# Reordered VectorE additions around a second top-2 routing, and an earlier low-part pass in a weight fold

## What was changed

Two places. In chunk zero of the folding, VectorE makes the low part of the left factor's first piece right after the split of the right factor's first piece, ahead of the second pieces, and TensorE multiplies it with the first half of the right factor before the left factor's second piece. Around the second routing, `c11_out(1)` goes ahead of `hgt_low(0, 1)`, and `c11_out(2)` and `c11_out(3)` stand on either side of `h2_out(1)`; before, `c11_out(3)` came after the comparisons and `count_equal`. The instructions are the same ones.

```diff
             for h, (a, b) in enumerate(m0_cols):
                 dve.wait_ge(m0_in[h], 16)
                 m_split(0, a, b, h + 1)
-            for h, (a, b) in enumerate(s0_cols):
-                s_low(0, a, b, h + 1)
+                if h == 0:
+                    s_low(0, *s0_cols[0], 1)
+            s_low(0, *s0_cols[1], 2)
...
             c11_out(0)
             h2_out(0)
             left_out(0)
+            c11_out(1)
             hgt_low(0, 1)
-            c11_out(1)
+            c11_out(2)
             h2_out(1)
-            c11_out(2)
+            c11_out(3)
             logits2 = found[:, :, LOGITS2:LOGITS2 + E]
...
             left_out(1)
             count_equal(0, TILES)
-            c11_out(3)
             choose(0, TILES)
...
             pe.wait_ge(m_lo_done, 1)
             for b in here:
                 folding(b, 0, False, True, False, False, (0,))
+            pe.wait_ge(s_lo_done, 1)
+            for b in here:
+                folding(b, 0, True, False, False, False, (0,))
             pe.wait_ge(s_hi_done, 2)
...
-            for b in range(KC):
-                pe.wait_ge(s_lo_done, 1 + b * P // S0_CUT)
+            for b in here:
+                folding(b, 0, True, False, False, False, (1,))
+            pe.wait_ge(s_lo_done, 2)
+            for b in later:
                 folding(b, 0, True, False, False, False)
```

## The program it belongs to

```python
def layer1(x):                       # language bias on the router's logits
    base = x @ W.T
    logits = x @ Wr.T + 5.0 * one_hot(language_id)
    gates = softmax over the top 2 of logits, zero elsewhere
    h = einsum('td,erd->ter', x, A)
    return base + 2.0 * einsum('ter,te,eor->to', h, gates, B)

def layer2(y):
    gates = softmax(y @ W_router.T), top 2, normalised
    h = einsum('td,erd->ter', y, lora_A)
    return y @ W_base.T + b_base + 2.0 * einsum('ter,eor,te->to', h, lora_B, gates)

out = x + layer2(layer1(x))
```

## The kernel as it stood

| | before |
|---|---|
| time, median of 3 runs | 72.54 us (72.44 to 72.99) |
| the profiled execution's own time | 72.67 us |
| its span in the trace | 70.9 us |
| PE busy | 66.8 us (94%) |
| DVE (VectorE) busy | 57.2 us (81%) |
| ACT (ScalarE) busy | 29.3 us (41%) |
| POOL (GpSimd) busy | 22.4 us (32%) |
| the chain that ended last, by engine | PE 81%, DVE 8%, DMA 5%, ACT 1% |

### One profiled run, no edit

The page is one execution under the profiler, slowest core; times in us unless marked ns, Lnnn a source line. Parts: engine busy times, 40 slices in busy tenths (PEclk is TensorE's granted clock), DMA queues, the critical chain, the costliest instruction groups (busy, mean ns, idle before and its releaser), DMA issues.

```text
span 70.9 us, 1147 instructions
## 1 busy us (share of the span) xinstructions
PE 66.8 (94%) x414; PEld 64.8 (91%) x414; DVE 57.2 (81%) x135; ACT 29.3 (41%) x54; POOL 22.4 (32%) x21
## 2 busy tenths in 40 slices
PE   5989999999999999999999999999999799999950
PEld 5969999999999999999999999999999699788940
DVE  1066799947589999999999999989899996779760
ACT  0730346516992458998998500190301001400000
POOL 4000000299999997000000000000000006999500
PEclk9999999999999999999999999999999999999999
DMA  0889999996000000000000000000000000009975
GB/s 2 231 304 325 392 414 407 406 386 249 21 0 0 0 0 0 0 9 0 5 0 0 0 0 0 0 0 0 0 0 9 0 0 0 0 5 357 376 273 178
DMA packets 3989, 7.71 MB, mean 109 GB/s; under 512 B 528, under 2 KB 1808, under 8 KB 3984
## 3 DMA queue, kind: packets, MB, share of 16 engines
q1 hardware_dynamic: 3696, 7.31, 27.8%
q10 hardware_dynamic: 288, 0.33, 1.4%
HBM read 5.54 MB, written 2.10 MB: 108 GB/s over the span
## 4 chain that ended last, share of the span: by engine, by line
PE 81%; DVE 8%; DMA 5%; ACT 1%; SPq 1%; issue 1%
PE ps L776 38%; PE ps L717 25%; PE ps L805 15%; DMA wm_f<-s 5%; PE ps L800 2%; DVE x_f L514 2%; DVE found L590 2%; DVE x_lo L582 1%; DVE top L523 1%; ACT x_hi L359 1%; DVE x_f L688 1%; ACT wm_hi L303 1%; SPq L238 1%; DVE x_f L596 0%; DVE below_max L529 0%
## 5 line engine op out<-in xcount | busy, mean ns | idle before, releaser
L284 POOL TENSOR_TENSOR b_lo<-b_f,b_hi 128x512 fp32r<-128x512 f32 x1 | 1.3, 1280 | 31.1 <-DVE turn_f L574 31.1
L776 PE MATMUL ps<-t_hi,wm_hi 128*128 128x392 f32 x24 | 8.3, 345 | 0.0
L776 PE MATMUL ps<-t_lo,wm_hi 128*128 128x392 f32 x24 | 8.2, 341 | 0.0
L776 PE MATMUL ps<-t_hi,wm_lo 128*128 128x392 f32 x24 | 8.2, 341 | 0.0
L274 POOL TENSOR_TENSOR wm_f<-x_f 128x512 f32<-128x512 f32 x2 | 3.6, 1792 | 12.1 <-DMA x_f<-xt 12.1
L717 PE MATMUL ps<-wm_hi 128*128 128x256 f32 (+1 forms) x32 | 6.2, 317 | 0.3 <-ACT wm_hi L303 0.3
L717 PE MATMUL ps<-wm_lo,wm_hi 128*128 128x256 f32 (+1 forms) x32 | 6.2, 315 | 0.0
L717 PE MATMUL ps<-wm_hi,wm_lo 128*128 128x256 f32 (+1 forms) x32 | 5.8, 309 | 0.0
L675 DVE TENSOR_TENSOR x_f<-ps,x_f 128x512 f32<-128x512 f32 x7 | 4.7, 690 | 1.2 <-PE ps L805 1.1
L717 PEld LDWEIGHTS ps<-wm_hi 128*128 128x128 f32 x32 | 5.2, 189 | 0.5 <-ACT wm_hi L303 0.5
L776 PE MATMUL ps<-r_hi,x_hi 128*128 128x392 f32 x16 | 5.5, 341 | 0.0
(11 more groups left out here) (112 smaller groups left out, 185.0 us busy)
## 6 DMA issues: line engine op xcount, KB each, us to landing
x_f<-xt SPq DMA_DIRECT2D x4, 512.0 KB, 9.4
out<-x_f SPq DMA_DIRECT2D x7, 256.0 KB, 2.1
wm_f<-wm SPq DMA_DIRECT2D x3, 580.0 KB, 6.7
c_f<-ar SPq DMA_DIRECT2D x1, 272.0 KB, 9.8
wm_f<-s SPq DMA_DIRECT2D x2, 128.0 KB, 3.1
turn_f<-s_late SPq DMA_DIRECT2D x1, 256.0 KB, 8.0
bias_all<-bias SPq DMA_DIRECT2D x1, 256.0 KB, 10.5
b_f<-b SPq DMA_DIRECT2D x1, 256.0 KB, 10.0
```

The source lines that it names most:

```text
L284: nc.gpsimd.tensor_tensor(b2_lo[:, :], b2_f[:, :], b2_hi[:, :].bitcast(F32), ALU.subtract).then_inc(b2_lo_done, 1)
L776: mm = nc.tensor.matmul(ps[:, bank, 0:SIDE], left(low_x, t, c), right(low_r, c), start=(clears and c == 0 and n == 0), stop=(c == 1 and n ...
```

## Timing with the edit

Run time went down by 0.99%.

Over 17 executions of each kernel the median fell from 72.69 us to 71.87 us; the ratio of the two kernels, worked out from the single executions, is 0.9901, with a 95% interval of 0.9878 to 0.9924, so 0.72 us were saved (0.55 to 0.89 us); the medians lie 0.82 us apart. All ratios here leave out executions more than 1.5% above the fastest of their kernel, which the medians keep. The profiled execution of the new kernel took 71.94 us, its span is 70.1 us instead of 70.9 us.

A forecast was written before the change was run, and what follows sets the result against it. TensorE, 94% busy, was taken to bound the kernel. The hole's 0.64 and chunk zero's 0.25 us sum to 0.89; less about 0.15, 72.54 - 0.74 = 71.8 us, range 71.5 to 72.25.

The forecast's parts named there:

- about even chances to more and to less than 1%: Whole kernel: faster by over 1% had chance 0.5, within 1% 0.47, slower 0.03.
- a hole on TensorE: Ahead of p3(3), which waits for c11_out(3): 0.53 + 0.11 = 0.64 us, which should close.
- VectorE's earlier gates: Second routing: gates come 0.2 to 0.4 us earlier, without c11_out(3) among them, so the turns behind can follow.
- `hgt_low` slipped: Second routing on VectorE: c11_out(1) ahead delays hgt_low by about 0.1 us, within what TensorE still has of p3(0).
- Chunk zero: Two matmuls move into TensorE's 0.31 us idle ahead of the second left piece; 0.25 to 0.30 us saved, 0.25 counted.
- a deduction for waits that did not come: First routing's turns: about 0.15 us taken off for small new waits, as nearly saturated VectorE may not follow TensorE.

## Review

### Why the prediction was right, and where its parts were off

The forecast was 71.8 us, 0.74 us less than before; the median is 71.87 us, and 0.72 us were saved. The prediction gave about even chances to more and to less than 1%; the saving is 0.99%, between 0.76% and 1.22%, which leaves that open.

**The main cause: a hole on TensorE.** In the kernel before, VectorE came to the addition that frees the fourth of four result banks (`c11_out(3)`) only after the second routing's comparisons, at 55.35 us, and TensorE's product into that bank (`p3(3)`) had to wait. The prediction put this hole at 0.53 us of lost issue and 0.11 us for a slow second start, 0.64 us in all. The traces bear it out in size: the time from the first token matmul to the last matmul is 45.26 us before, 44.58 us after, 44.60 us with the moves around the routing alone and 44.62 us where VectorE's order stays as before and `p3(3)` is put behind three other products on TensorE. That is 0.64 to 0.68 us, of about 0.72 us (0.55 to 0.89) measured in time.

**That it is the hole, and not VectorE's earlier gates.** The moves let VectorE end the second routing's gated products earlier too, as the prediction said: 7.86 us after the start of `p3(0)` instead of 8.22 us. The kernel with `p3(3)` later on TensorE keeps 8.22 us and saves as much (median 72.04 us against 72.62 us, 0.41 to 1.18 us by its ratio, 44.62 us in the stretch). The earlier gates were worth nothing that these runs show, since TensorE reached the turns (transposes) of those products after they were there in either case. Without them it was close: the second turn began 0.10 us after the gated products ended, after the whole change 0.42 us (58.94 against 58.52).

**`hgt_low` slipped as predicted, and harmlessly.** This subtraction on VectorE makes an operand of TensorE's `second(2)`, which follows `p3(0)`. The prediction said that with `c11_out(1)` ahead of it, it would start some 0.1 us later, within what TensorE still has of `p3(0)`. It started 0.10 us behind the start of `p3(0)` before (50.84 against 50.74) and 0.19 us behind it after the change (50.85 against 50.66), and `second(2)` followed `p3(0)` without a gap.

**Chunk zero: a hole that is not there in every execution, and a deduction for waits that did not come.** The prediction gave this part 0.25 us in full, for two matmuls that move into TensorE's idle 0.31 us ahead of the second left piece, and then took 0.15 us off the sum for new waits at the first routing's turns, because VectorE is nearly saturated. The first figure holds for the mechanism: in the traces the stretch from that piece to chunk one went from 3.18 to 2.95 us. The new waits did not come: with and without chunk zero's change the tokens' stretch differs by no more than 0.02 us (44.58 against 44.60 us, and 45.28 against 45.26 us). The one wait of that kind in these traces, 0.2 us, was in a kernel with chunk zero as before, the one with `c11_out(3)` moved alone.

What made this part small in the profiled pair lies ahead of the tokens. The hole is as long as the piece is late and TensorE is early, and both change with the execution. The piece's cast began at 4.76 us in the trace before and at 5.04 us after, which cost 0.28 us and more than undid the 0.23, so chunk one began 0.05 us later after the change. With chunk zero's change alone it began at 4.30 us, and there was no hole at all. With the moves around the routing alone it began at 4.75 us, and there was no hole either, as TensorE's second pair of matmuls started at 4.61 instead of 4.40 us. Of the four traces with the old order in chunk zero and the loads as they were, two have a hole there (0.31 and 0.18 us). That the tokens still began 0.08 us earlier comes from a second place where input was late, in the trace before:

```profile
16.94 1.05 ACT L314 CAST x_hi<-x_f 128x1024 fp32r<-128x1024 f32 x1 [0.58 <-DMA x_f<-xt]
18.42 0.50 ACT L323 COPY c_f<-ps 128x392 f32<-128x392 f32 x1
18.75 0.46 PE L717 MATMUL ps<-wm_hi,wm_lo 128*128 128x256 f32 x2
19.09 0.54 PE L717 MATMUL ps<-wm_hi,turn_hi 128*128 128x256 f32 x2
```

ScalarE casts the second group of tokens when it lands, ahead of its reads of the fold's first banks (to 18.92 us), and VectorE's low part of the first bank follows one of these (to 18.99 us). The fold's last block waits for both: it starts at 19.09, 0.34 us behind the pair at 18.75, where undisturbed pairs are 0.30 apart, and its next pair another 0.38 us later (19.47). After the change that cast began at 15.86 us and the block was not held: from chunk one to the first token matmul it took 14.22 us, before 14.35 us.

In time, chunk zero's change alone gave a ratio of 0.9970 (0.9939 to 1.0002), 72.43 us against 72.62 us. So it is worth between nothing and 0.44 us, and the runs settle neither the 0.25 us nor a smaller figure. That the sum came so near is in part luck: it took a hole of one profile for that of every execution, and the deduction of 0.15 us, made for waits that never came, made up for whatever chunk zero did not pay.

**What stays open.** With the second left piece loaded only behind the whole of chunk one, the change in chunk zero saved 0.85 us (75.51 to 74.66 us in the medians), far more than its two matmuls: in the profiled execution without it TensorE's matmuls behind the hole ran at about half pace. Whether that comes with the change or with the execution is not shown, and whether some of chunk zero's gain in the real kernel is of that kind was not separated: the six matmuls behind the second left piece take 1.05 us in the traces before and after, 1.46 us where only `p3(3)` was moved and 0.94 us with chunk zero alone, and the whole stretch to chunk one takes 3.18 to 3.57 us in the four traces with the old order and the loads as they were, 2.95 and 2.85 us in the two with the new.

### What to carry to other kernels

On an engine that is 94% busy, look in the chain of waits for the one stretch that another engine owns and find the single instruction that releases the busy engine; its place in the other engine's order is worth the start-to-start gap minus the usual pitch, and the slow second start behind it. Two cheap edits test such a reading: move the producer earlier, or move the waiting work later behind work that is ready; if both save the same, the hole was the cost. Give a hole that waits for a transfer less than its length in one profile, since its length is that execution's; other executions of the same order can have none.

### What the runs showed of the hardware that I had not expected

**TensorE's pace behind a wait.** Where the fold's second left piece was loaded late, the idle stretch of 1.28 us was followed by twelve matmuls that took 3.53 us (6.65 to 10.18), in the kernel with the change in chunk zero on top of that one of 1.64 us was followed by the same twelve in 2.00 us (6.97 to 8.97). The windows of the first (stretch, then PE busy time with its count, granted clock, DMA share and GB/s) don't show it:

```profile
5.40:6.60 1.20, 0.00 (x0) 1.00 1.02 393
6.60:8.50 1.90, 1.85 (x6) 1.00 1.00 404
8.50:10.20 1.70, 1.70 (x8) 1.00 1.05 420
10.20:12.50 2.30, 2.30 (x17) 1.00 1.05 392
```

The granted clock stands at 1.00, the 2.4 GHz level, in each of them, though the pace doubles at about 10 us. The first matmuls of the fold also ran at different paces: the first pair took 0.38 us from its start to the next pair in the trace before (4.02 to 4.40) and 0.57 us after the change (4.10 to 4.67), though TensorE's instructions are the same ones up to there. The Trainium skill, "TensorE: Matmul & The Clock Gate", in the section "What's actually happening", says that the number of slow matmuls at a kernel's start differs between runs of one kernel, and in "Seeing it yourself" that the recorded events of the clock can't always be trusted; the paces here, each from one execution, agree with both, but no run here shows the cause.

**Where VectorE and GpSimd both read on-chip memory, the first to start held up the other.** VectorE's subtraction of the first tokens took 1.22 us in the trace before, where it began 0.07 us ahead of GpSimd's addition:

```profile
13.67 1.22 DVE L444 TENSOR_TENSOR x_lo<-x_f,x_hi 128x1024 fp32r<-128x1024 f32 x1
13.74 2.29 POOL L274 TENSOR_TENSOR wm_f<-x_f 128x512 f32<-128x512 f32 x1 [12.11 <-DMA x_f<-xt]
```

and 2.32 us with the moves around the routing alone, where it began 0.10 us behind it:

```profile
14.03 1.33 POOL L274 TENSOR_TENSOR wm_f<-x_f 128x512 f32<-128x512 f32 x1 [12.40 <-DMA x_f<-xt]
14.13 2.32 DVE L444 TENSOR_TENSOR x_lo<-x_f,x_hi 128x1024 fp32r<-128x1024 f32 x1
```

The one that starts second is about 1 us longer. The Trainium skill, "SBUF — State Buffer", in the section "SBUF: two separate sides", states it so: the port pair that the two share is an exclusive lock and not a split of bandwidth, and where an instruction of VectorE has two inputs in that memory, as this one has, it or the one of GpSimd, whichever starts first, holds the pair to its end; the rows agree. It had no part in the gain: with the new order around the routing VectorE's subtraction of the second tokens took 1.22 us in one kernel and 2.02 us in the other (the whole change, and the moves around the routing alone), and the stretch from the first token matmul to the last was 44.58 and 44.60 us.
